# Graph attention on one core: two of five logit tiles clamped by VectorE, their log counts added by accumulating DMA, and part of the edge scatter moved beside the tables

## The diff under test

In each run, tiles 0 and 1 of the five are no longer made from a loaded mask: VectorE writes max(src_row + dst_bias, low_bias) to the logit buffer, where low_bias = dst_bias + least is one more small column step per block, and GpSimd then issues one DMA per tile that adds the log counts from DRAM onto the buffer. Tiles 2, 3 and 4 are made as before, by ScalarE and VectorE, in every block (the special case of the last block is gone), and only their masks are loaded. TensorE waits for both. GpSimd's scatter becomes a generator that is advanced between the DMAs of the runs, and 8 of its 62 groups move beside the tables.

```diff
@@ -46,7 +46,8 @@
...
 BANK_BLOCKS = 5
-LAYER_GROUPS = ((0, 21), (21, 42), (42, 62))
+TABLE_GROUPS = (0, 8)
+LAYER_GROUPS = ((8, 26), (26, 44), (44, 62))
 HIST_AT, RANKS_AT = 6, 16
@@ -139,7 +140,7 @@
...
             begin(nc, a, x, ident, wext, arow, counts, edges, project_first)
-            make_tables(nc, ident, halves_rows, log_counts)
+            make_tables(nc, a, ident, halves_rows, log_counts, edges)
 
@@ -578,7 +579,7 @@
...
 
-def make_tables(nc, ident, halves_rows, log_counts):
+def make_tables(nc, a, ident, halves_rows, log_counts, edges):
 
@@ -598,7 +599,13 @@
...
         pieces = [(j, k) for j in range(NB) for k in range(NB)]
+        scatter, _ = edge_scatter(nc, ctx, a, edges, "mts", *TABLE_GROUPS)
         with nc.Block() as block:
+            @block.gpsimd
+            def _(pool):
+                for _ in scatter(pool):
+                    pass
+
             @block.sync
@@ -705,7 +712,7 @@
...
 
-    def run(pool):
+    def steps(pool):
         pool.dma_start(slot[:], edges["slot"][:, first * G:last * G]).then_inc(tables_loaded, 16)
@@ -742,10 +749,11 @@
...
                                              stage[:, k, t - i * G, :], None).then_inc(scattered[k], 16)
+                yield t
         for k in range(STAGES):
...
 
-    return run
+    return steps, count * G
 
@@ -779,7 +787,10 @@
...
         OUT = 7
-        BIAS_AT = (0, 1, 3, 5, 6)
+        COLS = 5
+        ADDED = (0, 1)
+        KEPT = (2, 3, 4)
+        BIAS_AT = (0, 2, 4)
         MAX_IN_RUN = (4, 4, 4, 4, 4, 4, 4, 3, 3, 3, 3, 0)
@@ -791,12 +802,7 @@
...
         tile = lambda r, t: RUN_FIRST[runs[r][1]] + t
-        dve_tiles = lambda r: (2, 3, 4) if r >= (NB - 1) * RUNS else ()
-        act_tiles = lambda r: tuple(q for q in range(BT) if q not in dve_tiles(r))
-        dve_count, act_count = [0], [0]
-        for r in range(len(runs)):
-            dve_count.append(dve_count[-1] + len(dve_tiles(r)))
-            act_count.append(act_count[-1] + len(act_tiles(r)))
+        steps_done = lambda r: scatter_steps * (r + 1) // len(runs)
 
@@ -812,25 +818,27 @@
...
         dst_bias = sb("dst_bias", [P, 2, BT, HEADS])
+        low_bias = sb("low_bias", [P, 2, BT, HEADS])
         rden = sb("rden", [P, BT, HEADS])
...
         psO = ctx.enter_context(nc.psum_tensor(tag + "psO", [P, 2, 2, 512], f32))
-        scatter = edge_scatter(nc, ctx, a, edges, tag + "s", *LAYER_GROUPS[layer])
+        scatter, scatter_steps = edge_scatter(nc, ctx, a, edges, tag + "s", *LAYER_GROUPS[layer])
 
...
         bias_loaded, setup, max_done, col_steps = (sem(n) for n in ("bias_loaded", "setup", "max_done", "col_steps"))
-        act_biased, dve_biased, logit_ready, turned, exp_ready, prob_used = (
-            sem(n) for n in ("act_biased", "dve_biased", "logit_ready", "turned", "exp_ready", "prob_used"))
+        act_biased, clamped, logit_ready, turned, exp_ready, prob_used = (
+            sem(n) for n in ("act_biased", "clamped", "logit_ready", "turned", "exp_ready", "prob_used"))
+        mask_added = [sem(f"mask_added{k}") for k in range(2)]
         o_kept, o_turned, out_steps = (sem(n) for n in ("o_kept", "o_turned", "out_steps"))
...
             j, c, h = runs[r]
-            n = (j * CHUNKS + c) * BT + q
+            n = (j * CHUNKS + c) * len(KEPT) + KEPT.index(q)
             return n % M_BUFS, n // M_BUFS
@@ -842,16 +850,15 @@
...
             for c in range(CHUNKS):
-                for q in range(BT):
-                    n = (j * CHUNKS + c) * BT + q
+                for i, q in enumerate(KEPT):
+                    n = (j * CHUNKS + c) * len(KEPT) + i
                     old = n - M_BUFS
                     if old < 0:
-                        loads.append((-1 + (q + 9) / 100, 1, ("mask", j, c, q, None, 0)))
+                        loads.append((-1 + (n + 9) / 100, 1, ("mask", j, c, q, 0)))
                     else:
-                        oc, oq = divmod(old, BT)
+                        oc, oi = divmod(old, len(KEPT))
                         r = oc * HEADS + HEADS - 1
-                        by = (dve_biased, dve_count[r] + dve_tiles(r).index(oq) + 1) if oq in dve_tiles(r) else (act_biased, act_count[r] + act_tiles(r).index(oq) + 1)
-                        loads.append((first_unit[r - 1] + BIAS_AT[oq], 1, ("mask", j, c, q) + by))
+                        loads.append((first_unit[r - 1] + BIAS_AT[oi], 1, ("mask", j, c, q, len(KEPT) * r + oi + 1)))
         loads.sort(key=lambda l: l[:2])
@@ -864,16 +871,35 @@
...
                     else:
-                        _, j, c, q, biased, free = load
-                        if free:
-                            sp.wait_ge(biased, free)
+                        _, j, c, q, free = load
+                        wait(sp, act_biased, free)
                         k, _ = mask_slot(j * RUNS + c * HEADS, q)
...
             def _(pool):
-                scatter(pool)
+                scattering = scatter(pool)
+
+                def add_masks(r):
+
+                    j, c, h = runs[r]
+                    first, width = RUN_FIRST[c] * P, RUN_TILES[c] * P
+                    for i, q in enumerate(ADDED):
+                        row = (j * BT + q) * P
+                        pool.wait_ge(clamped, len(ADDED) * r + i + 1)
+                        pool.dma_start(logit[:, r % 2, q, 0:width], log_counts[row:row + P, first:first + width], accum_op=ALU.add).then_inc(mask_added[r % 2], 16)
+
+                add_masks(0)
+                done = 0
+                for r in range(len(runs)):
+                    if r + 1 < len(runs):
+                        add_masks(r + 1)
+                    while done < steps_done(r):
+                        next(scattering)
+                        done += 1
+                for _ in scattering:
+                    pass
 
@@ -896,31 +922,28 @@
...
                     dve.wait_ge(max_done, (j + 1) * MAXIMA)
-                    step = Chain(dve, col_steps, j * 4)
+                    step = Chain(dve, col_steps, j * COLS)
                     tiles = slice(j * BT, (j + 1) * BT)
...
                     step(nc.vector.tensor_tensor(dst_bias[:, j % 2], att[:, tiles, HEADS:2 * HEADS], col[:, 1], ALU.subtract))
-
-                def add_bias(r, q):
+                    step(nc.vector.tensor_tensor(low_bias[:, j % 2], dst_bias[:, j % 2], least[:, tiles, :], ALU.add))
+
+                def clamp(r, q):
 
                     j, c, h = runs[r]
-                    width = RUN_TILES[c] * P
-                    k, uses = mask_slot(r, q)
+                    first, width = RUN_FIRST[c] * P, RUN_TILES[c] * P
                     if r >= 2:
                         dve.wait_ge(turned, run_end(r - 2))
-                    dve.wait_ge(mask_loaded[k], 16 * (uses + 1))
-                    nc.vector.tensor_scalar(logit[:, r % 2, q, 0:width], mask[:, k, 0:width], dst_bias[:, j % 2, q, h:h + 1], None, ALU.add).then_inc(dve_biased, 1)
+                    nc.vector.tensor_scalar(logit[:, r % 2, q, 0:width], src_row[:, h, first:first + width], dst_bias[:, j % 2, q, h:h + 1],
+                                            low_bias[:, j % 2, q, h:h + 1], ALU.add, ALU.max).then_inc(clamped, 1)
 
...
                     first, width = RUN_FIRST[c] * P, RUN_TILES[c] * P
-                    if q in dve_tiles(r):
-                        dve.wait_ge(dve_biased, dve_count[r] + dve_tiles(r).index(q) + 1)
-                    else:
-                        dve.wait_ge(act_biased, act_count[r] + act_tiles(r).index(q) + 1)
+                    dve.wait_ge(act_biased, len(KEPT) * r + KEPT.index(q) + 1)
                     part = logit[:, r % 2, q, 0:width]
@@ -945,20 +968,23 @@
...
                 columns(0)
-                for q in range(BT):
+                for q in ADDED:
+                    clamp(0, q)
+                for q in KEPT:
                     finish_logit(0, q)
...
                     ahead = [n for n in range(MAXIMA) if max_run[n] == run] if j + 1 < NB else []
-                    for q in range(BT):
-                        if q < len(ahead):
-                            maximum(j + 1, ahead[q])
-                        if r + 1 < len(runs):
-                            if q < len(dve_tiles(r + 1)):
-                                add_bias(r + 1, dve_tiles(r + 1)[q])
-                            finish_logit(r + 1, q)
-                        if run == 0 and j and q == 1:
+                    if r + 1 < len(runs):
+                        for q in ADDED:
+                            clamp(r + 1, q)
+                    for i in range(HEADS):
+                        if i < len(ahead):
+                            maximum(j + 1, ahead[i])
+                        if r + 1 < len(runs) and i < len(KEPT):
+                            finish_logit(r + 1, KEPT[i])
+                        if run == 0 and j and i == 1:
                             output(j - 1)
@@ -973,7 +999,7 @@
...
                     k, uses = mask_slot(r, q)
```

(11 more changed lines are left out.)

## The computation

```python
def _gat_layer(x, src, dst, W, a_src, a_dst, b):
    h = (x @ W).reshape(N, H, C)
    alpha_s = jnp.einsum('nhc,hc->nh', h, a_src)
    alpha_d = jnp.einsum('nhc,hc->nh', h, a_dst)
    e = jax.nn.leaky_relu(alpha_s[src] + alpha_d[dst], NEG_SLOPE)
    m = jax.ops.segment_max(e, dst, num_segments=N)
    ex = jnp.exp(e - m[dst])
    den = jax.ops.segment_sum(ex, dst, num_segments=N)
    alpha = ex / (den[dst] + 1e-16)
    msg = h[src] * alpha[:, :, None]
    out = jax.ops.segment_sum(msg, dst, num_segments=N)
    return out.reshape(N, H * C) + b
...
for l in range(W.shape[0]):
    x = jax.nn.relu(_gat_layer(x, src, dst, W[l], att_src[l], att_dst[l], bias[l]))
```

```python
msg = jax.nn.relu(x[src] + edge_attr @ We + be)
aggr = jax.ops.segment_sum(msg, dst, num_segments=x.shape[0])
```

## Baseline

| what | us |
|---|---|
| median of 3 runs | 6724.25 (6713.17 to 6725.31) |
| the profiled execution's own time | 6717.18 |
| its span | 6715.4 |
| VectorE busy | 4176.6 (62%) |
| TensorE matmul busy | 4017.2 (60%) |
| GpSimd busy | 3424.4 (51%) |
| ScalarE busy | 2747.4 (41%) |
| log-count tables | about 1742 to 1985 |
| first attention layer, runs | about 2073 to 2850 |

### Profiler output for the unedited kernel

The page is one execution under the profiler, slowest core; times in us unless marked ns, Lnnn a source line. Parts: engine busy times, 40 slices in busy tenths (PEclk is TensorE's granted clock), DMA queues, the critical chain, the costliest instruction groups (busy, mean ns, idle before and its releaser), DMA issues. The chain is left out here.

```text
span 6715.4 us, 64068 instructions
## 1 busy us (share of the span) xinstructions
PE 4017.2 (60%) x22802; PEld 2366.8 (35%) x22802; DVE 4176.6 (62%) x4408; ACT 2747.4 (41%) x3720; POOL 3424.4 (51%) x2713
## 2 busy tenths in 40 slices
PE   2111111111345888938889568887868886788785
PEld 1111010110232444524445334444533333555553
DVE  1434443233479999779998699996579993222223
ACT  1000000000235888738888378885046661111111
POOL 0888888888218880068830288500000005777773
PEclk6555555555667999969999789999978885555555
DMA  9222222222693332133332233321711212222222
GB/s 331 13 7 16 19 22 8 0 0 0 205 323 123 123 116 102 46 107 117 125 118 71 83 112 122 125 89 40 233 66 64 72 47 52 53 53 54 53 54 29
DMA packets 363335, 570.34 MB, mean 85 GB/s; under 512 B 168174, under 2 KB 246028, under 8 KB 358927
## 3 DMA queue, kind: packets, MB, share of 16 engines
q1 hardware_dynamic: 185086, 495.29, 21.5%
q0 software_dynamic: 174720, 69.73, 9.1%
q10 hardware_dynamic: 3216, 1.23, 0.1%
HBM read 451.64 MB, written 114.40 MB: 84 GB/s over the span
## 5 line engine op out<-in xcount | busy, mean ns | idle before, releaser
L313 POOL DMA_INDIRECT counts<-plcell_add,plcell_slot x806 | 1305.8, 1620 | 429.0 <-issue 233.5
L1522 POOL DMA_INDIRECT emxg<-xtab,emsrc x832 | 790.7, 950 | 264.7 <-issue 252.9
L396 DVE TENSOR_REDUCE plnlow<-plsame 128x13 f32<-128x1664 bf16 x62 | 117.1, 1888 | 1031.5 <-DMA counts<-plcell_add,plcell_slot 1031.5
L329 PE MATMUL plrows<-ident,plcell 128*128 128x128 f32 x806 | 186.6, 422 | 946.6 <-DVE plsame L388 945.9
L644 ACT ACT_TABLE_LOAD x1 | 1.3, 1283 | 1705.5 <-PE mtps L632 1705.5
L1513 POOL IOTA emlocal_id<- 128x128 f32 x1 | 0.2, 238 | 1255.8 <-POOLq L1052 1255.8
L1578 DVE TENSOR_TENSOR emmsg<-emps_m,emxg 128x384 f32<-128x384 f32 x208 | 116.0, 558 | 812.2 <-DMA emxg<-xtab,emsrc 792.0
L1616 PE MATMUL emps_a<-emmsg,emsame 128*128 128x96 f32 x1664 | 455.7, 453 | 145.7 <-DVE emsame L1574 128.3
L1616 PEld LDWEIGHTS emps_a<-emmsg,emsame 128*128 128x128 f32 x1664 | 404.8, 311 | 380.2 <-issue 377.1
L329 PEld LDWEIGHTS plrows<-ident,plcell 128*128 128x128 f32 x806 | 162.1, 225 | 979.6 <-DVE plsame L388 978.7
L1042 PE MATMUL ga0psE<-ident,ga0logit 128*128 128x128 f32 x2500 | 359.7, 289 | 190.5 <-DVE ga0logit L925 177.0
(11 more groups left out here) (320 smaller groups left out, 9314.2 us busy)
## 6 DMA issues: line engine op xcount, KB each, us to landing
counts<-plzeros SPq DMA_DIRECT2D x32, 1250.0 KB, 32.2
mthalf<-counts SPq DMA_DIRECT2D x50, 800.0 KB, 10.1
log_counts<-mtlogs SPq DMA_DIRECT2D x25, 1600.0 KB
ga0near<-log_counts SPq DMA_DIRECT2D x50, 800.0 KB, 4.4
ga1near<-log_counts SPq DMA_DIRECT2D x50, 800.0 KB, 4.3
ga2near<-log_counts SPq DMA_DIRECT2D x50, 800.0 KB, 4.4
ginhalf<-counts SPq DMA_DIRECT2D x50, 800.0 KB, 7.2
dotlogs<-log_counts SPq DMA_DIRECT2D x25, 1600.0 KB, 6.6
```

What stands on the lines that cost most here:

```text
L313: nc.gpsimd.indirect_dma_start(counts[t % 2][:, :], bass.IndirectOffsetOnAxis(ap=cell_slot[:, g % 2, j:j + 1], axis=0), cell_add[:, g % 2, ...
L329: last = nc.tensor.transpose(rows[:, j * P:(j + 1) * P], cell[:, g * G + j:g * G + j + 1].to_broadcast([P, P]), ident[:])
L396: step(nc.vector.reduce_sum(nlow[:], same[:], axis=AX.X))
L1522: nc.gpsimd.indirect_dma_start(xg[:, h, t, :], None, xtab[:, :], bass.IndirectOffsetOnAxis(ap=src[:, h, t:t + 1], axis=0)).then_inc(gather ...
```

## Forecast, written ahead of the run

VectorE was taken to set the pace in four of five blocks of an attention layer. 6724 - 195 (VectorE) + 20 (accumulating DMAs) + 20 (scatter beside the tables) = 6569, rounded to 6570 us; range 6490 to 6690.

## On the chip

The edit hardly moved the run time (+0.31%).

The changed kernel takes 6741.22 us (median of 10 runs, 6733.44 to 6750.22) against 6721.5 us for the kernel before on the same chip (10 runs, 6712.89 to 6730.04). The ratio is 1.0031, 95% interval 1.0021 to 1.0041: slower by 0.3%, where 2% faster was forecast.

What follows compares the result with a forecast made beforehand.

Steps and rivals of the forecast that it cites:

- VectorE's saving: Attention layers: clamps of 0.77 us replace 96 finishing passes of 1.34, 55 us less per layer; with less waiting, 195 in all.
- 10 us of waiting for ScalarE's tiles: Each layer: ScalarE makes three bias passes per run instead of five, cutting 10 of VectorE's 35 us of waiting.
- the 177 us that TensorE was said to wait for logits: Attention layers of the kernel before: TensorE was said to wait 177 us per layer for logits.
- The accumulating DMAs: Attention layers: 120 DMAs of 512 or 576 KB per layer, priced from plain loads landing in about 7 us; 20 us added.
- 11 us of slack: Each run: the pair of accumulating DMAs has about 11 us before TensorE asks; slack is thin in the last block.
- The scatter beside the tables: Tables stage: eight groups, 104 scatters at 0.12 us each, at least 13 us, 20 with interference.
- The strongest way to the other side: Layers: a pair takes 14.5 us, longer than a run; 180 runs add about 200 us, 6920 us; chance of slower 0.12.

## Afterwards

### Why the prediction was wrong

The forecast was 6570 us: 195 us saved by VectorE's shorter work, 20 paid to the accumulating DMAs, 20 to the scatter beside the tables. Measured: 6741 us, 0.3% slower.

**What the main cause is.** Adding the log counts by accumulating DMA costs in the layers nearly all that the clamps save. With the same DMAs as plain copies the kernel took 6626 us, 1.6% under the kernel before; with them cut to about an eighth of their bytes 6614 us, 1.8% under it. In each layer the clamps save 50 us (765 to 715) and the accumulation takes some 40 of them back. In the first layer these are 40.6 us, and the windows split them: 31.5 are more idle time of TensorE, 9.1 more busy time (671.2 us against 662.1) for the same work, at a mean granted clock of 0.96 against 0.98. The clock stood at its lower level, 1.2 GHz, for 60 us of this layer in the changed kernel and for 23 us with the small DMAs.

**VectorE's saving: right in size, too high in what it brings.** The step was 96 finishing passes of 1.34 us replaced by clamps of 0.77, 55 us per layer, plus 10 us of waiting for ScalarE's tiles. A clamp took 0.81 us (median; 0.83 on average), and VectorE's busy time in the first four blocks fell by 52 to 55 us. With the accumulating DMAs cut to 128 columns, these blocks were 55 us shorter (578 against 634). VectorE's wait for ScalarE in them fell from 22.4 to 9.9 us, as forecast, but the clamps, which now stand first in each run, waited 9.8 us for TensorE to free the buffer, so VectorE's idle time fell by only 4 us (27 to 23). The last block, where VectorE is idle half of the time and ScalarE now makes three tiles of five instead of two, became 3 us longer. A layer was thus 50 us shorter, not 65, 150 in all for a forecast 195. One row was misread on the way: of the 177 us that TensorE was said to wait for logits in a layer, 103.9 are the one wait ahead of the layer's first tile, and 73 lie inside it.

**The accumulating DMAs: the term that failed.** I took their landing from a plain 512 KB load (about 7 us), counted 11 us of slack, and charged 20 us for the three layers. The runs showed 117 (against plain copies) to 128 (against small ones): the last packet of a run's pair of accumulating DMAs ended 11.2 us after the start of its first clamp on average, and 12.8 in the runs that open a chunk. Two things were missed. First, an accumulating packet of 4096 B took 328 ns in a DMA engine and a plain one 159 (medians): the pair's engine time doubled, and the engines went from 34% to 74% busy in the four blocks. Second, the slack is used up unevenly, above all in every fourth run, when a new chunk begins: of the 31 us by which TensorE's idle time ahead of a run's first tile exceeds that with small DMAs (61 against 30 in the first layer), 27 lie in the 14 runs that open a chunk. There three masks (512 KB each) and half a row for the maxima (800 KB) are issued just ahead of the pair, on the same engines. Timeline of the changed kernel there (start, length, engine, line), the run that begins at 2374 us:

```profile
2359.45 1.53 DVE L939 TENSOR_SCALAR ga0logit<-src_row,ga0dst_bias,ga0low_bias 128x1024 f32<-128x1024 f32 x2
2359.55 0.32 SPq L872 DMA_DIRECT2D ga0near<-log_counts  x1
...
2359.91 1.75 SPq L878 DMA_DIRECT2D ga0mask<-log_counts  x3
...
2360.55 1.89 POOL L891 DMA_DIRECT2D ga0logit<-log_counts  x2 [1.94 <-DVE ga0logit L939]
...
2368.52 1.28 DVE L948 SCALAR_TENSOR_TENSOR ga0logit<-src_row,ga0least,ga0logit 128x1024 f32<-128x1024 f32 x1
...
2374.03 1.30 PE L1069 MATMUL ga0psE<-ident,ga0logit 128*128 128x128 f32 x5 [5.87 <-issue]
2374.75 2.14 DVE L919 CUSTOM_DVE_ANT_0 ga0unused<-ga0near,src_row 128x1600 bf16<-128x1600 f32 x1
2375.37 0.79 ACT L1026 ACTIVATE ga0prob<-ga0psE,ga0src_fifth 128x640 f32<-128x640 f32 x1 [5.34 <-PE ga0psE L1069]
```

VectorE was done with the run's last tile at 2369.8, the pair's last packet ended at 2373.4, and TensorE, idle for 5.87 us, started at 2374.0. The granted clock stood at 1.2 GHz from 2370.7 to 2377.5, and these five turns took 1.30 us, where five took 0.77 at 2.4 GHz. What was lost is not made up: ScalarE makes the next run's biased tiles between its exponentials, the exponentials wait for TensorE, and so VectorE waits for ScalarE before it can finish that next run (46.7 us in the four blocks, and 9.9 with small DMAs). With the accumulating DMAs kept and the loads beside them cut to 128 columns, the kernel took 6635 us, 1.2% under the kernel before: without the collision the slow accumulation costs about 7 us per layer (722 against 715).

**The scatter beside the tables: expected 20 us, cost 33.** I priced its DMA time and took for granted that GpSimd would be done before the tables. It was not. A scatter took GpSimd 0.97 us with VectorE idle, and also when one of VectorE's 3.5 us passes began after it. The 39 of the 104 scatters that began within such a pass took 3.1 to 4.2 us: each ended 0.84 to 0.92 us after the pass did. The changed kernel beside the tables:

```profile
1847.11 3.49 DVE L661 TENSOR_TENSOR mtcnt<-mthalf 128x3200 f32<-128x3200 uint16 x1 [2.45 <-DMA mthalf<-counts]
1848.34 3.10 POOL L750 DMA_INDIRECT sorted_edges<-mtsstage,mtsslot  x1 [0.30 <-issue]
1850.52 3.48 DVE L668 SCALAR_TENSOR_TENSOR mtlogs<-mtlogs 128x3200 f32<-128x3200 f32 x1
...
1855.15 0.97 POOL L750 DMA_INDIRECT sorted_edges<-mtsstage,mtsslot  x1 [0.30 <-issue]
1856.24 3.49 DVE L661 TENSOR_TENSOR mtcnt<-mthalf 128x3200 f32<-128x3200 uint16 x1 [2.24 <-DMA mthalf<-counts]
1856.42 4.15 POOL L750 DMA_INDIRECT sorted_edges<-mtsstage,mtsslot  x1 [0.31 <-issue]
1859.65 3.48 DVE L668 SCALAR_TENSOR_TENSOR mtlogs<-mtlogs 128x3200 f32<-128x3200 f32 x1
...
1860.57 0.58 POOL L731 DMA_DIRECT2D mtsfeat<-in_edge_attr_dram  x1
```

The Trainium skill, page "SBUF — State Buffer", section "Who interferes with whom", says that a VectorE instruction with two SBUF inputs contends with a GpSimd one that reads SBUF; the trace agrees, 0.97 us against 3.10 and 4.15. The last scatter ended at 2015 us, the tables' last tile was turned at 1979, and the way from there to the first layer was 33 us longer than before; the tables themselves took 7 us more. With this part alone on the kernel before the time rose by 33 us (0.50%). Taken out of the changed kernel it gave 14 us, since the layers then had to take these scatters themselves and grew by 17, 11 and 1 us: a pair took no longer there, but GpSimd, busy with scatters, issued more of them late (15, 16 and 3 of 60 by over 2.5 us, instead of 5, 4 and 4).

**The strongest way to the other side was named.** It was that a pair takes 14.5 us from its first clamp to its landing, longer than a run, so that every run waits for it, for 200 us in all. By its own figures that is too little: against runs of 13.1 us the 144 runs of the first four blocks would give 202 us, and the 36 of the last blocks, at 10.5 us, another 144. The mechanism was the right one, a transfer that lands too late for TensorE; the pair took 11.2 us on average, it struck in part of the runs, and it cost 117 to 128 us in the layers. The chance given to a slower kernel was 0.12.

**What stays open.** With no scatter in the layers each was about 15 us shorter. The pair took no less time from its issue (9.1 us against 8.8), so it was not the shared queue; no pair was then issued over 1.0 us late, and VectorE's passes, with no scatter beside them, were some 8 us shorter in sum. How the 15 us split between these two was not told apart. Between the layers the changed kernel takes 3 to 5 us longer, which no run was made for. The last block's 3 us are there with small DMAs too; that they come from ScalarE's third tile is likely, but no run tried it alone.

### What to carry to other kernels

Moving an addition from a compute engine into a DMA is not free even where DMA engines look two thirds idle: price the accumulating bytes at their own rate, and lay them beside the loads that are issued at the same moment, not beside the average share. A transfer that stands between two engines in every step of a two-buffer pipeline has to make its deadline in the worst step, above all every fourth run here, where the waits also cost granted clock. Work put on an idle engine under a stage with a hard end has to be priced beside its neighbours and not at its time when alone: if it outlasts the stage, all the overhang is paid in full.

### What was unexpected of the hardware

- An accumulating DMA packet from DRAM to SBUF took 328 ns for 4096 B and 366 ns for 4608 B (medians). With the same DMAs as plain copies it was 159 and 178 ns: a factor of 2.1. Its issue on GpSimd took 1.00 us (median), that of the same DMA as a plain copy 0.57 us.
- Gathers by row numbers that were never written, probably one and the same row for all partitions, landed after 23.0 us (median) instead of 2.4, and their packets of 3072 B took 1394 ns instead of 180.
- A GpSimd copy of 128x416 took 0.54 us with VectorE idle and 3.88 us when it began together with VectorE's 3.49 us addition of two SBUF inputs.
- An indirect scatter that GpSimd began within such a pass of VectorE ended only 0.84 to 0.92 us after the pass. Its plain loads of the edge features did not wait: begun within a pass, they took 0.50 to 0.58 us, as without one.
